# Two local attention layers of an 8-core kernel: another order for preparing queries and keys and for the norms, and the squares on another engine

### What does this kernel compute?

```python
x = layernorm(x + attn(x))        # dense causal attention, 16 heads, score times rel_emb[distance]
x = layernorm(x + ffn(x))         # ffn: two layers (DEPTH = 2) of _layer
def _layer(x, ...):               # 8 heads of 64, window 512
    h = shift_token(x)            # second half of the features one token later
    q, k, v = split(h @ wqkv, 3)
    q, k = l2norm(q) * qs, l2norm(k) * ksc       # l2norm: t / max(norm(t), 1e-12)
    q, k = rotary_xpos(q, k)      # q*cos*scale + rotate_half(q)*sin*scale; k divides by scale
    o = local_attention(q, k, v)  # own block of 512 and the one before, mask, softmax
    x = x + o @ wo
    h = layernorm(shift_token(x)) * lg + lb
    a, g = split(h @ w1 + b1, 2)
    return x + (a * gelu(g)) @ w2 + b2
```

### What does the change do?

Four things are done in both local layers. The query and key of a head pair, of which 16 are numbered in order, start one slot sooner (pairs 5 to 15 at the slot of their first unit minus 8, where it was minus 7; pairs 1 to 4 at minus 6, where it was minus 5), and except for pairs 1 to 4 they take four slots where they took five, so that the last group ("kn") comes at minus 5, where it was minus 3, and for pairs 1 to 4 at minus 4. VectorE's last step for a side moves to the head of the slot behind its group. The norm steps are listed one row group at a time, at new slots, and come behind the turn and the inverse in VectorE's order, and behind the context copy in ScalarE's. VectorE makes the squares in place of GpSimd. A bank of a sum of squares counts as left after the logarithm, not after the exponential. In the dense stage VectorE's wait for the input is put one pass of 31 slots later.

```diff
@@ -147,7 +147,7 @@
 COMPUTE_SIGNALS = (
     "init", "nw", "grp", "taken", "sqd", "rb", "prod", "bias_ln", "bias_e", "biasd",
     "score", "near", "prob", "tri", "ctxd", "ctxc", "ctxt", "inv", "normd", "dve",
-    "act_l", "dve_l", "sql", "bd", "t1",
+    "act_l", "ln_l", "dve_l", "sql", "bd", "t1",
     "hf", "ac", "wo", "res",
     "lcast", "lsq", "lst", "lmu", "lvar", "lrs", "lrs_sb", "lsub", "lapply", "lapply_p", "w1", "gelu", "mtt", "w2", "w2res")
 DMA_SIGNALS = (
@@ -357,15 +357,24 @@
     return 3 * i if i < 4 else 12 + 5 * (i - 4)
 
 
+SoftNorm = namedtuple("SoftNorm", "tag t casts sums applies")
+
+
 def soft_norms(l):
 
-    il = ((("il", l), 0, 29), (("il", l), 1, 47))
-    return il if l else (("ln1", 1, -7), ("ln1", 2, 5), ("ln1", 3, 17)) + il
+
+    def steps(tag, t, first, sums, applied):
+        return SoftNorm(tag, t, range(first, first + 8), sums, range(applied, applied + 8))
+    if l:
+        return steps(("il", 1), 0, 27, 35, 37), steps(("il", 1), 1, 47, 55, 57)
+    return (SoftNorm("ln1", 1, (-7, -7, -6, -6, -5, -5, -4, -4), -3, (0, 0, 1, 1, 2, 2, 3, 3)),
+            steps("ln1", 2, 5, 13, 15), steps("ln1", 3, 24, 32, 34),
+            steps(("il", 0), 0, 34, 43, 45), steps(("il", 0), 1, 54, 62, 64))
 
 
 def soft_before(l, tag, t):
 
-    order = [(a, b) for layer in (0, 1) for a, b, _ in soft_norms(layer)]
+    order = [(norm.tag, norm.t) for layer in (0, 1) for norm in soft_norms(layer)]
     i = order.index((tag, t))
     return order[i - 1] if i else ("ln1", 0)
 
@@ -377,19 +386,19 @@
     plan = {n: [] for n in range(LFIRST, NLG + 2)}
     for i in range(16):
         b, p = divmod(i, 4)
-        end = lstart(i) - 2
+        first = lstart(i) - (6 if 1 <= i <= 4 else 8 if i else 7)
         if 1 <= i <= 4:
             steps = (("q", "k"), ("qr", "qn"), ("kr", "kn"))
         else:
-            steps = (("q",), ("k",), ("qr",), ("qn", "kr"), ("kn",))
+            steps = (("q",), ("k",), ("qr", "qn"), ("kr", "kn"))
         for j, kinds in enumerate(steps):
-            plan[end - len(steps) + j] += [LGroup(kind, b, p) for kind in kinds]
+            plan[first + j] += [LGroup(kind, b, p) for kind in kinds]
     fill = [(n, LGroup("v", b, i)) for b, slots in
-            enumerate(((-6, -5, -4, -3), (6, 7, 8, 9), (27, 28, 29, 30), (36, 37, 38, 47)))
+            enumerate(((-6, -5, -4, -3), (6, 7, 8, 9), (27, 28, 29, 30), (45, 46, 47, 48)))
             for i, n in enumerate(slots)]
     fill += [(20 * b - 1 + d, LGroup("o", b - 1, d)) for b in (1, 2, 3) for d in range(8)]
-    for tag, t, at in soft_norms(l):
-        fill += [(at + 4, LGroup("sm", t, tag)), (at + 5, LGroup("sq", t, tag))]
+    for norm in soft_norms(l):
+        fill += [(norm.sums, LGroup("sm", norm.t, norm.tag)), (norm.sums + 1, LGroup("sq", norm.t, norm.tag))]
     for n, g in fill:
         plan[n].insert(1, g)
     plan[NLG + 1] += [LGroup("o", 3, d) for d in range(8)]
@@ -408,6 +417,8 @@
         return k.s.lmu.at(g.i, g.b)
     if g.kind == "sq":
         return k.s.lvar.at(g.i, g.b)
+    if g.kind in ("qn", "kn"):
+        return k.s.ln_l.at(l, *g)
     return (k.s.dve_l if g.kind in ("qr", "kr") else k.s.act_l).at(l, *g)
 
 
@@ -909,6 +920,7 @@
             e.memset(k.HF[:, :, 0:1], 0.0).then_inc(*k.s.init.tick("hfpad"))
         if n == 6 * NU + 3:
             e.memset(k.XT[:, 6:8, 0:1], 0.0).then_inc(*k.s.init.tick("xtlow"))
+        if n == 7 * NU + 3:
             e.wait_ge(*k.s.ld_x.at())
 
 
@@ -993,24 +1005,38 @@
 def vector_local(k, e, l):
     v = local_views(k)
     for n in range(LFIRST, NLG + 2):
+        for g in LPLAN[l].get(n - 1, ()):
+            if g.kind in ("qn", "kn"):
+                vector_local_take(k, e, v, l, g)
         for g in LPLAN[l][n]:
-            if g.kind not in ("q", "k", "v", "sm") and n <= NLG:
+            if g.kind in ("qr", "kr", "o", "sq") and n <= NLG:
                 vector_local_take(k, e, v, l, g)
-        for tag, t, at in soft_norms(l):
-            if 0 <= n - at < 4:
-                for d in (2 * (n - at), 2 * (n - at) + 1):
-                    vector_soft_cast(k, e, tag, t, d)
-            elif 0 <= n - at - 7 < 4:
-                for d in (2 * (n - at - 7), 2 * (n - at - 7) + 1):
-                    vector_soft_apply(k, e, v, l, tag, t, d)
+            elif g.kind in ("q", "k"):
+                vector_local_square(k, e, v, l, g)
         if n >= 2 and LUNITS[n - 2].last:
             vector_local_turn(k, e, v, l, n - 2)
         if n >= 3 and LUNITS[n - 3].last:
             vector_local_inverse(k, e, v, l, n - 3)
+        for norm in soft_norms(l):
+            for d in range(8):
+                if norm.casts[d] == n:
+                    vector_soft_cast(k, e, norm.tag, norm.t, d)
+                if norm.applies[d] == n:
+                    vector_soft_apply(k, e, v, l, norm.tag, norm.t, d)
         if n == NLG + 1:
             vector_local_inverse(k, e, v, l, NLG - 1)
             for g in LPLAN[l][n]:
                 vector_local_take(k, e, v, l, g)
+
+
+def vector_local_square(k, e, v, l, g):
+
+    s = block_side(g.b, g.i, g.kind)
+    e.wait_ge(*k.s.act_l.at(l, *g))
+    if s >= 2:
+        b0, i0 = divmod((s - 2) // 2, 4)
+        e.wait_ge(*lgrp(k, l, LGroup(g.kind + "n", b0, i0)))
+    e.tensor_tensor(v.SQ[s % 2], v.QB[s % 4], v.QB[s % 4], op=ALU.mult).then_inc(*k.s.sql.tick(l, *g))
 
 
 def vector_local_take(k, e, v, l, g):
@@ -1256,16 +1282,16 @@
         for g in LPLAN[l][n]:
             if g.kind in ("q", "k", "v", "qn", "kn", "sm"):
                 scalar_local_take(k, e, v, l, g)
-        for tag, t, at in soft_norms(l):
-            if 0 <= n - at < 4:
-                for d in (2 * (n - at), 2 * (n - at) + 1):
-                    scalar_soft_square(k, e, tag, t, d)
-            elif n == at + 6:
-                scalar_soft_scale(k, e, v, tag, t)
-            elif 0 <= n - at - 8 < 4:
-                scalar_soft_out(k, e, v, tag, t, (2 * (n - at - 8), 2 * (n - at - 8) + 1))
         if n >= 2 and LUNITS[n - 2].last:
             scalar_local_context(k, e, v, l, n - 2)
+        for norm in soft_norms(l):
+            for d in range(8):
+                if norm.casts[d] == n:
+                    scalar_soft_square(k, e, norm.tag, norm.t, d)
+                if norm.applies[d] == n - 1:
+                    scalar_soft_out(k, e, v, norm.tag, norm.t, (d,))
+            if n == norm.sums + 2:
+                scalar_soft_scale(k, e, v, norm.tag, norm.t)
 
 
 def scalar_local_prob(k, e, v, l, n):
@@ -1295,8 +1321,8 @@
         if s:
             b0, i0 = divmod((s - 1) // 2, 4)
             e.wait_ge(*k.s.dve_l.at(l, "kn" if s % 2 == 0 else "qn", b0, i0))
-        e.activation(v.L, bank, AF.Ln, bias=v.tiny).then_inc(*k.s.ac.tick())
-        e.wait_ge(*k.s.ac.latest())
+        e.activation(v.L, bank, AF.Ln, bias=v.tiny).then_inc(*k.s.ln_l.tick(l, *g))
+        e.wait_ge(*k.s.ln_l.at(l, *g))
         e.activation(v.L, v.L, AF.Exp, scale=-0.5).then_inc(*k.s.act_l.tick(l, *g))
     else:
         tag, t = g.i, g.b
@@ -1559,9 +1585,10 @@
         for g in LPLAN[l][n]:
             if g.kind in ("q", "k"):
                 gpsimd_local_side(k, e, v, l, g)
-        for tag, t, at in soft_norms(l):
-            if 0 <= n - at - 7 < 4:
-                gpsimd_soft_row(k, e, v, tag, t, 2 * (n - at - 7) + 1)
+        for norm in soft_norms(l):
+            for d in range(1, 8, 2):
+                if norm.applies[d] == n:
+                    gpsimd_soft_row(k, e, v, norm.tag, norm.t, d)
         if n >= 4 and LUNITS[n - 4].last:
             gpsimd_local_norm(k, e, v, l, n - 4)
         if n == 0:
@@ -1582,7 +1609,6 @@
     if s >= 2:
         b0, i0 = divmod((s - 2) // 2, 4)
         e.wait_ge(*k.s.dve_l.at(l, g.kind + "n", b0, i0))
-    e.tensor_tensor(v.SQ[s % 2], v.QB[s % 4], v.QB[s % 4], op=ALU.mult).then_inc(*k.s.sql.tick(l, *g))
     e.wait_ge(*(k.s.ld_cq if g.kind == "q" else k.s.ld_ck).at(l, g.b))
     e.tensor_tensor(v.T1[s % 2], v.QB[s % 4], v.CB[g.kind][:, 0, :], op=ALU.mult).then_inc(*k.s.t1.tick(l, s))
 
```

### What did one profiled run look like?

How to read it: one execution, slowest core, us unless ns; L and a number is a source line. 1 busy time by engine, 2 the same in 40 slices (tenths; PEclk the granted TensorE clock), 3 DMA queues, 4 the chain that set the end, 5 groups by cost and what they waited for, 6 DMA issues and landing times.

```text
span 2266.2 us, 30970 instructions; the slowest of 8 cores (2247.8 to 2266.2 us)
## 1 busy us (share of the span) xinstructions
PE 1988.3 (88%) x10248; PEld 787.2 (35%) x10248; DVE 926.4 (41%) x1373; ACT 993.4 (44%) x1307; POOL 669.5 (30%) x765
## 2 busy tenths in 40 slices
PE   6899999889866786899999999778778999999994
PEld 3233333223322232344444444223223443444442
DVE  2555555445556666333112211335653431134213
ACT  0676766565356666453112111456654431222122
POOL 3344434331256565300000001455653001001101
PEclk9999999989978897999999999889879999999997
DMA  8041010120420110144434446300002447446842
GB/s 125 12 121 20 11 20 10 38 38 14 99 75 1 57 57 1 32 72 75 80 67 78 75 76 97 70 10 20 20 1 37 68 74 140 73 84 117 157 76 87
DMA packets 42874, 134.96 MB, mean 60 GB/s; under 512 B 5856, under 2 KB 10080, under 8 KB 40928
## 3 DMA queue, kind: packets, MB, share of 16 engines
q0 software_dynamic: 28496, 98.68, 26.2%
q1 hardware_dynamic: 14224, 34.30, 4.5%
HBM read 206.46 MB, written 16.78 MB: 99 GB/s over the span
## 4 chain that ended last, share of the span: by engine, by line
PE 71%; issue 7%; DVE 7%; ACT 6%; DMA 6%; POOL 2%; DVEq 0%; ACTq 0%; POOLq 0%; SPq 0%
PE PS L842 14%; PE PS L828 12%; PE PS L829 12%; PE PS L737 5%; PE PS L694 5%; PE PS L636 4%; PE PS L672 3%; DMA POOL<-w1P 3%; PE PS L756 3%; PE PS L642 2%; PE PS L802 2%; PE PS L743 2%; ACT SQT L1277 2%; PE PS L649 1%; DMA HF<-xT 1%
## 5 line engine op out<-in xcount | busy, mean ns | idle before, releaser
L828 PE MATMUL PS<-HF,POOL 128*128 128x512 bf16 (+1 forms) x1408 | 533.5, 379 | 11.2 <-DMA POOL<-w1P 8.7
L829 PE MATMUL PS<-HF,POOL 128*128 128x512 bf16 (+1 forms) x1408 | 532.9, 379 | 0.0
L842 PE MATMUL PS<-POOL 128*128 128x512 bf16 (+1 forms) x1408 | 319.2, 381 | 4.2 <-DMA POOL<-w2P 4.2
L1167 DVE SCALAR_TENSOR_TENSOR POOL<-PS,SMALL,POOL 128x512 bf16<-128x512 f32 (+1 forms) x176 | 132.1, 750 | 445.2 <-ACT POOL L1402 445.0
L1402 ACT ACTIVATE POOL<-PS,SMALL 128x512 f32<-128x512 f32 (+1 forms) x176 | 121.1, 688 | 426.6 <-PE PS L829 426.5
L1229 ACT ACTIVATE SQT<-PS,DS 128x1024 bf16<-128x1024 f32 (+1 forms) x231 | 251.8, 1122 | 101.1 <-DVE PS L923 56.8
L1636 POOL DMA_DIRECT2D POOL<-w1P x88 | 46.9, 533 | 590.2 <-PE PS L829 553.5
L828 PEld LDWEIGHTS PS<-HF,POOL 128*128 128x128 bf16 (+1 forms) x1408 | 136.5, 97 | 186.6 <-issue 21.8
L842 PEld LDWEIGHTS PS<-POOL 128*128 128x128 bf16 (+1 forms) x1408 | 132.6, 98 | 191.5 <-issue 48.9
L829 PEld LDWEIGHTS PS<-HF,POOL 128*128 128x128 bf16 (+1 forms) x1408 | 137.2, 97 | 164.2
L1604 POOL TENSOR_TENSOR SQT<-SQT,SMB 128x256 bf16<-128x256 bf16 (+1 forms) x144 | 141.4, 983 | 137.3 <-ACT SQT L1277 136.9
(11 more groups left out here) (161 smaller groups left out, 2568.3 us busy)
## 6 DMA issues: line engine op xcount, KB each, us to landing
POOL<-w1P POOLq DMA_DIRECT2D x88, 512.0 KB, 5.6
POOL<-w2P POOLq DMA_DIRECT2D x32, 704.0 KB, 6.7
XT<-xT SPq DMA_DIRECT2D x4, 2048.0 KB, 13.3
POOL<-CSH SPq DMA_DIRECT2D x16, 512.0 KB, 3.9
x1spill<-XT SPq DMA_DIRECT2D x4, 2048.0 KB, 9.3
XT<-x1spill POOLq DMA_DIRECT2D x16, 512.0 KB, 9.5
outT<-XT SPq DMA_DIRECT2D x8, 1024.0 KB, 4.9
POOL<-wqkD POOLq DMA_DIRECT2D x8, 512.0 KB, 5.7
```

Of the source, the lines that this page charges most:

```text
L828: e.matmul(a[0:aw], w[:, c, 0, 0:aw], rhs, start=c == 0, stop=c == 7)
L829: mm = e.matmul(g[0:aw], w[:, c, 1, 0:aw], rhs, start=c == 0, stop=c == 7)
L842: mm = e.matmul(y, w[0:kw, kk, :], k.MC[0:kw, kk, 512 * half:512 * half + 512], start=kk == 0, stop=kk == NK - 1)
L1167: e.scalar_tensor_tensor(k.MC[0:aw, kk, 512 * half:512 * half + 512], ffn_bank(k, th, i, 0)[0:aw], lnp(k, l, "b1a")[0:aw, kk:kk + 1], gelu ...
```

### How fast was the old version?

| | before |
|---|---|
| time, median of 3 | 2266.22 us (lowest 2265.45) |
| profiled execution | 2267.75 us, span 2266.2 us (slowest of 8 cores, 2247.8 to 2266.2) |
| TensorE (PE) busy | 1988.3 us, 88% |
| VectorE (DVE) busy | 926.4 us, 41% |
| ScalarE (ACT) busy | 993.4 us, 44% |
| GpSimd (POOL) busy | 669.5 us, 30% |
| granted clock, mean of each core | 0.939 to 0.949 |

### What was expected?

TensorE was taken to bound the kernel as a whole, but not the local stretches, where short waits cost time. Gains 25 + 18 + 8 + 6 + 10 = 67 us, 10 given back: 2266 - 67 + 10 = 2209; predicted 2208 us, between 2170 and 2248.

### Faster or slower?

Change in run time: -1.2%.

| | before | after |
|---|---|---|
| time, median | 2265.9 us | 2235.7 us |
| ratio, 95% interval | | 0.9876 [0.9858, 0.9894] |
| span of the profiled execution | 2266.2 us | 2234.5 us |
| VectorE, GpSimd busy | 926.4, 669.5 us | 965.6, 613.8 us |

The change makes the kernel 1.24% faster, 28 us by the ratio. The forecast was 58 us less, and faster by over 2% with a chance of 0.60. The time lies within the forecast's range, and the gain is half of what was forecast. In some executions of every kernel the cores of one die run at a lower granted clock and take longer, and the ratios here compare only executions without that.

A forecast was written before the change was run, and what follows sets the result against it.

The forecast's parts named there:

- Where the change acts: Local layers: TensorE, 156 us idle in both stretches, loses time to short waits on a chain with too little slack.
- the waits for prepared keys: First local layer: TensorE's 14.2 us wait for prepared queries and keys, three quarters of it taken as gain.
- 25 us in layer 0: First local layer: gain from shorter TensorE waits for prepared keys, transposed sums and the norm's exponential.
- 18 us in layer 1: Second local layer: gain from the same waits, fewer there, with TensorE 70.5 us idle against 86.
- the squares' 8 us of gain: Both local layers: GpSimd sheds a 1.11 us square, shortening preparation and some waits for exponentials, 8 us.
- 10 us of cost: Local layers: VectorE takes 64 squares, 35 us; some delay bank releases or a take, so 10 us is given back.
- the strongest way to the other side: Local layers: waits only change their name, some 25 us come back, 2240 us; within 2% had chance 0.35.
- The turn and the norm's bank: First local layer: TensorE's waits of 15.0 us (three quarters gained) and 9.0 us (a third gained).
- three terms: First local layer: separate gains from TensorE's waits for prepared keys (14.2 us), transposed sums (15.0) and norm's exponential (9.0).
- The dense stage: Dense stage: VectorE no longer stands 6.5 us for the input, a gain of 6 us.
- The clock: Local stretches: with shorter gaps part of the low granted clock (0.83 and 0.85) goes, an estimated 10 us.

### Why was the prediction wrong: right waits, wrong price?

In what follows a layer's time is the time from its first exponential of scores to its last, the median of the 8 cores. Before it was 307.6 us in local layer 0 and 274.9 us in local layer 1, after it was 295.0 and 260.4 us, 27 us less in both together. A side is the query or the key of a head pair. The turn is VectorE's transposition of the summed context, for which TensorE waits before the next context matmuls. Single waits are those of the profiled core in layer 0.

**Main cause of the measured outcome.** The net gain is that of the new preparation of queries and keys. It consists of the sooner and fewer slots and of VectorE's last step for a side at the head of the next slot. Put alone into the kernel before, it gave a ratio of 0.9877 [0.9856, 0.9898], against 0.9876 for the whole change. Taken out of the changed kernel, it left 1.0027 [1.0006, 1.0048]. How much of it the slots carry and how much the place of the last step was not separated. The rest of the change nets to about nothing: in the changed kernel the new norm slots save the two layers 16.6 us and the squares on VectorE cost 13.4 us.

**Where the change acts: right.** The forecast said that TensorE loses its time in the local layers to short waits on a chain with too little slack, and that the wait of scores for prepared queries and keys would go. In layer 0 it was 14.2 us and is gone. With the old preparation put back into the changed kernel it was 14.2 us again.

**The step that failed: a wait removed was counted as time gained.** The forecast took three quarters of the waits for prepared keys (14.2 us) and for the turn (15.0 us), and a third of the wait for the bank that the norm's exponential frees (9.0 us), as gain. It made 25 us in layer 0, 18 us in layer 1, and 41 us with the squares' 8 us of gain and 10 us of cost. The waits went almost wholly, 37 of the 38 us in layer 0. But TensorE's idle time fell only from 86.5 to 77.5 us in layer 0 and from 66.2 to 59.1 us in layer 1, 16 us in place of 41. On the profiled core, scores' waits for exponentials rose from 15.6 to 26.0 us in layer 0, and the waits for a bank that VectorE's pair of steps frees rose from 20 to 40 us. The forecast named this change of name as the strongest way to the other side, with 2240 us, and the kernel took 2235.7. The mechanism was seen and its weight was set too low.

**The turn and the norm's bank: the waits went, but mostly for another reason.** The forecast put the 15.0 us down to VectorE's order, turn before norm steps, and to the norm steps being spread. With the new preparation alone, at the old order and the old norm slots, this wait was already 6.6 us. For the rest either of the two is enough: with the norm steps put back ahead of the turn it was 2.1 us, and with the old norm slots under the new order 0.2 us. The forecast put the end of the 9.0 us down to the bank being free after the logarithm. With the new preparation alone, and the bank freed as before, it was 0.9 us. A likely reason for both is that VectorE ran late behind sides that were not ready: its wait ahead of the last step of a side was 41.8 us in layer 0 before, and 20.0 us with the new preparation alone. So the forecast counted three terms where one cause had most of the effect.

**The squares: a second term that failed.** The forecast counted 8 us of gain for GpSimd's relief and 10 us given back by VectorE, with a square at half of GpSimd's 1.11 us. That duration was right (0.54 us), but the duration is not the cost. VectorE stood idle 53.3 us in layer 0 ahead of the squares, 44.0 of them for ScalarE's copy, while steps that free a bank stood behind. With the squares put back on GpSimd, the wait of the swapped halves for their bank fell from 15.6 to 7.0 us and the two layers took 542.0 us in place of 555.4, with no overlap between the cores of the two kernels. So the squares on VectorE cost 13 us net, where the forecast had 2. That kernel's ratio, 0.9837 [0.9758, 0.9917], is too wide to show it, but the median span of its cores is 2213.9 us against 2229.2 us with the change. The Trainium skill, "GPSIMD Engine Reference", section 4.1, advises VectorE for an elementwise product and puts GpSimd at about half its speed for two inputs. The traces agree on the duration (0.54 against 1.11 us) and not on the choice, here between an engine whose queue frees the banks and one with slack.

**The new norm slots: real, and not priced by themselves.** With two row groups of a norm in a slot at the old slots, the changed kernel's ratio was 0.9951 [0.9919, 0.9983] and its layers took 16.6 us more. The new slots have a price of their own. In layer 0 the change is 22 us ahead after 40 of the 72 units and loses 16 of them in the next eight (30.6 us before, 46.3 after), where two norms, the outputs and the last block's values meet; with the old norm slots those eight took 35.7 us. With the squares on GpSimd, the two layers are 9.6 us shorter than with the new preparation alone, and these 9.6 us are all the other edits together.

**The dense stage: right.** VectorE's wait of 6.5 us for the input does not show any more, and the first local exponential starts 4.5 us earlier (median of the cores, 615.1 and 610.6 us). In the kernel before with the new preparation alone, which keeps that wait, it starts at 617.1 us. In the five kernels made from the changed one it starts at 607.1 to 609.5 us.

**The clock: about right.** The forecast added 10 us, as an estimate. Of the two levels, 1.2 and 2.4 GHz, the granted clock was on average 0.83 and 0.85 of the higher in the two layers before, and 0.85 and 0.91 after (profiled core). The same number of matmuls took 11 us less in the two layers by the medians of the cores, and 15.7 us less on the profiled core. So of the 27 us some 40% came as shorter matmuls and not as waits that went.

**Between the layers: nothing forecast, 7 us lost.** From the last exponential of layer 0 to the first of layer 1 it takes 513.2 us before and 520.5 after; 4 of the 7 us are idle time of TensorE. On the profiled core 3 of its 4 us lie ahead of the first feed-forward matmul, where the last context matmuls with 512 columns ran at 0.64 us a pair and at 0.41 before. With the new preparation alone this stretch was 518.6 us, with the old preparation in the changed kernel 516.6. What lengthens it is not settled.

**What stays open.** The bank release at the logarithm, the later wait in the dense stage and the new slots of the last block's values (45 to 48, where they were 36, 37, 38 and 47) were not run by themselves. The waits of the sums of squares for their bank (15.7 us in layer 0) stood at 15.7 to 17.8 us in every kernel with the new preparation, the squares on either engine, and moving VectorE's last step behind the pair of steps that frees the bank left them at 17.8 us. What they need was not found.

### What carries over to other kernels?

A wait that goes away from a chain of many short waits is worth its length only until the next one in line, so price the gain by the slack to that next wait. Here 37 us of waits went in layer 0; TensorE's idle time fell by 9 us and the layer shortened by 12.6. Ask also whether several waits have one late queue behind them, since the first edit that cures it takes the gain of the others. Before an operation is moved to a faster engine, read what that engine's in-order queue frees for others, and what the operation waits for: its wait is paid by all that stands behind it, and that can be more than its duration saves.

### What did the runs show of the hardware that was not expected?

- A bf16 product of 128x512 takes 0.54 us on VectorE on average and 1.11 to 1.15 us on GpSimd, in the same place of the same kernel; the shortest on VectorE took 0.41 us and the median was 0.43. With the squares gone from GpSimd, its other product of the same side didn't get shorter: 1.36 us, against 1.28 us with the squares on it.
- A last step of 0.69 us (median) placed a few steps later on VectorE made ScalarE wait 26.3 us for it in place of 9.8 in one layer, while ScalarE's wait for TensorE at the same instruction fell from 24.7 to 16.2 us. The kernel became 15 us slower: one buffer ties the two queues together.
- The same 1146 matmuls of local layer 1 kept TensorE busy for 201.7 us at a mean granted clock of 0.91, and for 213.3 us at 0.85 (profiled core).
